# Two expert stages with accumulating stores, and a reordered last stage, of an eight-stage graph and expert kernel

**Profiler page.** One profiled execution on the slowest core, in us unless ns is written; L12 is line 12 of the kernel. 1 busy time (PEld: TensorE's weight loads), 2 busy tenths in 40 slices (PEclk: granted clock), 3 DMA queues, 4 the chain that ended last, 5 costly groups with the idle time before them and its releaser, 6 DMA issues.

```text
span 1293.2 us, 20096 instructions
## 1 busy us (share of the span) xinstructions
PE 1089.7 (84%) x6480; PEld 953.2 (74%) x6481; DVE 822.6 (64%) x1799; ACT 560.8 (43%) x911; POOL 418.7 (32%) x341
## 2 busy tenths in 40 slices
PE   5669997499999936895699997499989995888998
PEld 4548997388888835895477775489978984778886
DVE  7875565588888857775666664745554676554443
ACT  1123333177777724661465653433342343443110
POOL 2041331256777614523133332022302333061011
PEclk9969998599999976895799999799999997889999
DMA  8402833734444450607011112422114212041000
GB/s 303 161 12 94 328 110 94 252 110 134 128 132 134 133 163 20 260 7 244 25 47 43 49 41 68 140 68 87 35 65 171 73 35 102 1 123 32 25 33 29
DMA packets 63385, 132.94 MB, mean 103 GB/s; under 512 B 9638, under 2 KB 40508, under 8 KB 62548
## 3 DMA queue, kind: packets, MB, share of 16 engines
q1 hardware_dynamic: 47444, 90.49, 20.6%
q0 software_dynamic: 13024, 38.66, 9.9%
q10 hardware_dynamic: 2848, 2.88, 0.6%
HBM read 110.18 MB, written 21.83 MB: 102 GB/s over the span
## 4 chain that ended last, share of the span: by engine, by line
PE 60%; issue 17%; DVE 10%; DMA 5%; POOL 4%; ACT 2%; SPq 1%; POOLq 0%; DVEq 0%; ACTq 0%
PE psum L573 14%; PE psum L575 13%; PE psum L574 13%; PE psum L1553 7%; PE psum L752 3%; POOL probs L1070 3%; PE psum L1536 3%; PE psum L1177 2%; DVE normed L597 1%; PE psum L1514 1%; DMA x_rows<-normed 1%; PE psum L1529 1%; PE psum L1467 1%; POOL sorted_rows L2440 1%; PE psum L624 1%
## 5 line engine op out<-in xcount | busy, mean ns | idle before, releaser
L1070 POOL TENSOR_TENSOR probs<-probs,adj_rows 128x1354 f32<-128x1354 f32 x33 | 96.0, 2909 | 253.6 <-ACT probs L833 253.6
L970 DVE TENSOR_TENSOR pt_lo<-psum,pt_hi 128x512 fp32r<-128x512 f32 x132 | 81.0, 640 | 140.3 <-ACT pt_hi L863 140.2
L1778 DVE TENSOR_TENSOR w_up_lo<-expert_w,w_up_hi 128x1024 fp32r<-128x1024 f32 x116 | 140.3, 1225 | 42.1 <-ACT w_up_hi L1606 34.6
L573 PE MATMUL psum<-values_hi,pt_hi 128*128 128x256 f32 x484 | 141.9, 293 | 14.1 <-DVE pt_lo L970 14.0
L863 ACT CAST pt_hi<-psum 128x512 fp32r<-128x512 f32 x132 | 68.1, 551 | 183.3 <-PE psum L752 177.4
L1606 ACT CAST w_up_hi<-expert_w 128x1024 fp32r x116 | 121.4, 1048 | 47.0 <-DVE target_row L1768 27.0
L575 PE MATMUL psum<-values_hi,pt_lo 128*128 128x256 f32 x484 | 137.1, 283 | 0.0
L574 PE MATMUL psum<-values_lo,pt_hi 128*128 128x256 f32 x484 | 136.6, 282 | 0.0
L1553 PE MATMUL psum<-expert_w,ht_rest 128*128 x464 | 109.8, 379 | 0.8 <-ACT ht_rest L1637 0.8
L1886 POOL DMA_INDIRECT y_rows<-slot_y,target_row x58 | 57.3, 988 | 161.7 <-DVE slot_y L1817 113.7
L573 PE MATMUL psum<-w_up_hi,xt_hi 128*128 128x512 f32 x232 | 104.1, 449 | 0.8 <-issue 0.5
(11 more groups left out here) (409 smaller groups left out, 2939.4 us busy)
## 6 DMA issues: line engine op xcount, KB each, us to landing
adj_rows<-in_adj SPq DMA_DIRECT2D x30, 677.0 KB, 4.8
expert_w<-in_L_ffn_W SPq DMA_DIRECT2D x16, 1024.0 KB, 11.0
expert_w<-in_L_ffn_Wgu SPq DMA_DIRECT2D x8, 1024.0 KB, 9.1
adj_t_rows<-in_adj_t SPq DMA_DIRECT2D x10, 677.0 KB, 8.3
gathered<-y_rows SPq DMA_DIRECT2D x8, 512.0 KB, 5.7
expert_w<-in_L_ffn_Wd SPq DMA_DIRECT2D x8, 512.0 KB, 11.4
routed_raw<-in_f_routed_out SPq DMA_DIRECT2D x4, 1024.0 KB, 9.5
mask_dram<-mask_bias SPq DMA_DIRECT2D x10, 338.5 KB, 5.8
```

Source lines behind the costliest of these rows:

```text
L573: eng.matmul(o, lhs[0], rhs[0], start=start, stop=False)
L970: v.tensor_tensor(pt_lo[:, n_ % NPT, 0:w_ * P], psum[:, turn_bank(x, n_), 0:w_ * P], pt_hi[:, n_ % NPT, 0:w_ * P].bitcast(F32), ALU.subtra ...
L1070: ins = p.tensor_tensor(probs[:, r % NPROB, 0:N], probs[:, r % NPROB, 0:N], adj_rows[:, r % NADJ, :], ALU.mult)
L1778: v.tensor_tensor(up_lo_of[x][parity][:, :, cols], up_w[:, e, :, cols].rearrange("p o k n -> p (o k) n"), up_hi_of[x][parity][:, :, cols]. ...
```

**Old kernel.**

| | us |
|---|---|
| median of 3 runs | 1291.29 |
| lowest and highest of them | 1288.43, 1291.92 |
| the profiled execution | 1294.92 |
| its span, first to last instruction | 1293.2 |
| mean granted clock of TensorE, of full speed | 0.911 |

**Computes.**

```
x: [1354, 256]; adj: [1354, 1354] of 0 and 1
x = x + L0_gnn(ln(x), adj);  x = x + L0_ffn(ln(x))
x = x + L1_gnn(ln(x), adj);  x = x + L1_ffn(ln(x))
x = x + L2_gnn(ln(x), adj);  x = x + L2_ffn(ln(x))
x = x + L3_gnn(ln(x), adj);  x = x + L3_ffn(ln(x))

def L1_ffn(t):                     # 8 experts, 256 -> 1024 -> 256, the best two per row
    gates = softmax(t @ Wr + br); top_vals, top_idx = top_k(gates, 2); top_vals /= sum
    out = sum over e of combine[:, e] * (relu(t @ W1[e] + b1[e]) @ W2[e] + b2[e])
def L2_ffn(x):                     # 8 experts, 256 -> 2 x 512 (silu(g) * u) -> 256, the best two
    out = sum over e of comb[:, e] * ((silu(g) * u) @ Wd[e] + bd[e])
def L3_ffn(x):                     # shared branch, and two of four experts of one of two groups
    flat = layernorm(x) * ln_scale + ln_bias
    out_shared = swiglu(flat @ shared_in_w.T) @ shared_out_w.T + shared_out_b
    routed = cnt @ expert_out_bias + sum over e of comb[:, e] * (swiglu(flat @ expert_in_w.T) @ expert_out_weight[e].T)
    return out_shared + routed
```

**Change tried.** It does six things.

1. A slot's rows are multiplied by their gate at the read-out (`keep_y`). The gates of a slot come from one more one-hot product: POOL splits the gates into three bfloat16 parts, VectorE multiplies the slot's one-hot with each (638 columns, three times), TensorE adds 22 matmuls of 87 columns, VectorE reduces them to `slot_gate`. In L1_ffn ScalarE scales the down bias of each slot by the gates.
2. A store accumulates: the transfer adds its rows to rows of DRAM. `acc_rows` holds the residual before the stage's slots begin (11 stores on SP during L1_gnn and L2_gnn), `other_rows` zeros (13 stores of zeros for both on SP in L0_gnn). In L1_ffn all stores add into `acc_rows`, each waiting for the one before it to land; in L2_ffn the odd slots add into `other_rows`.
3. The last two slots (`LATE`) are not stored: VectorE builds a one-hot of their target rows, and TensorE multiplies it with the high and low part of the slot's rows, 4 matmuls of 256 columns per tile. VectorE adds this to the loaded sum. The loads (3 transfers, or 6 and an addition on POOL in L2_ffn) wait for store 26 alone. Statistics follow tile by tile.
4. Gathers and up biases run one slot further ahead in POOL's order. The normalized rows are stored from SP's queue, between the up and the down weights.
5. L2_gnn's attention weights are loaded and reduced at the start of L1_ffn.
6. In the last stage the shared bias becomes a ninth row of the count product; all six turns go first; the first hidden blocks stand around the gate chunks; sorted rows load in six pairs at once; their turns stand behind shared tiles 6 to 9; the routed weights' low parts are cut in quarters between other steps.

```diff
 def keep_y(k, parity, half):
...
+    by = slot_gate[:, k:k + 1] if isinstance(k, int) else slot_gate[:, bass.ds(k, 1)]
     if x == "L1_ffn":
-        ins = v.tensor_tensor(slot_y[:, parity, :], psum[:, 5, 0:D], bias_down[parity][:], ALU.add)
+        v.wait_ge(s.down_bias_scaled, k + 1)
+        ins = v.scalar_tensor_tensor(slot_y[:, parity, :], psum[:, 5, 0:D], by, bias_down[parity][:], ALU.mult, ALU.add)
     else:
-        ins = v.tensor_copy(slot_y[:, parity, :], psum[:, 5, 0:D])
+        ins = v.tensor_scalar(slot_y[:, parity, :], psum[:, 5, 0:D], by, None, ALU.mult)
...
 def store(k, parity):
-    p.indirect_dma_start(y_rows, bass.IndirectOffsetOnAxis(target_row[:, k:k + 1], 0), slot_y[:, parity, :], None)
+    if k == 0:
+        p.wait_ge(s.acc_stored, ACC_SET + begun["acc_stored"] + 16 * TILES)
+    elif x == "L1_ffn":
+        p.wait_ge(s.y_stored[1 - parity], begun["stored"][1 - parity] + 16 * ((k - 1) // 2 + 1))
+    p.indirect_dma_start(other_rows if x == "L2_ffn" and parity else acc_rows, ..., slot_y[:, parity, :], None,
+                         compute_op=ALU.add)
...
 for k in range(SLOTS):                      # POOL
-    load(k + 3); load_up_bias(k + 2); store(k); load_down_bias(k + 2)
+    load(k + 4); load_up_bias(k + 3); store(k) if k < STORED; load_down_bias(k + 2)
...
 # VectorE, after the last slot
-for c, (t0, w_) in enumerate(GROUPS): wait y_loaded; 4 x resid += gathered * gate; wait y_scaled; add; 4 x row_stats
+late_rest(0); keep_y(SLOTS - 1); late_rest(1)
+for c, (t0, w_) in enumerate(GROUPS):
+    v.wait_ge(y_loaded[c], ...)
+    if x == "L2_ffn": v.wait_ge(s.late_hot, begun["late_hot"] + LATE + c + 1)
+    for t in range(t0, t0 + w_):
+        v.wait_ge(s.y_ready, begun["y_ready"] + SLOTS + t + 1)
+        v.tensor_tensor(resid[:, t, :], psum[:, LATE_BANKS[t % 7], 0:D], resid[:, t, :], ALU.add)
+        if t > 0: row_stats(v, t - 1)
+        if t == 7: attention_lo(v) in L1_ffn; weights_lo(v, NEXT[x])
...
 def f_pool(p):
-    for t in range(TILES):
-        p.tensor_tensor(resid[:, t, :], resid[:, t, :], bias_rows[:], ALU.add).then_inc(s.bias_added, 1)
...
 # TensorE, last stage
-turn(0); turn(1); turn(2); chunk(0); turn(3); turn(4); chunk(1); turn(5); chunk(2)
-hidden_block(0, 0); logits(); hidden_block(0, 1 to 3); rank()
+turn(0 to 5); hidden_block(0, 0); chunk(0 to 2); hidden_block(0, 1); logits(); hidden_block(0, 2 to 3); rank()
...
 # VectorE, last stage
-weights(); shared(0); f_out_lo(v, 1); hidden_(2); shared(1); f_out_lo(v, 2); hidden_(3)
-split all sorted pairs; shared(2); shared(3); targets(); f_out_lo(v, 3); f_out_lo(v, 4); hidden_(NF)
+shared tile 0; weights(); shared tiles 1, 2; hidden_(2, with quarters of f_out_lo 1); tiles 3 to 5 with quarters of 2
+hidden_(3, with quarters of 2 and 3); tiles 6 to 10, a sorted pair's split behind each of 6 to 9 (two behind 8 and 9)
+targets(); f_out_lo(v, 4) in quarters; hidden_(NF)
```

More of the change, by code:

```diff
@@ L46 @@
 SLOTS = (2 * N + E * (P - 1)) // P
+LATE = 2
+STORED = SLOTS - LATE
 LAG = 2
@@ L1637, in keep_h, with scale_bias, step @@
                 a.copy(ht_rest[:], psum[:, 2 + NH_, :]).then_inc(s.ht_kept, 1)
-            def step(k, parity, first=False, last=False):
+            def scale_bias(k, parity, half):
+                a.wait_ge(s.down_bias_loaded[parity], (half + 1) * 16)
+                if isinstance(k, int) and k == 0:
+                    a.wait_ge(s.split_step, begun["split_step"] + SPLIT_STEPS["slot_gates"])
+                a.activation(bias_down[parity][:], bias_down[parity][:], ACT.Copy,
+                             scale=slot_gate[:, k:k + 1] if isinstance(k, int) else slot_gate[:, bass.ds(k, 1)]).then_inc(
+                    s.down_bias_scaled, 1)
+            def step(k, parity, half, first=False, last=False):
                 if not last:
                     keep_x(k + 1, 1 - parity)
+                if not first and x == "L1_ffn":
+                    scale_bias(k - 1, 1 - parity, half)
                 if x == "L2_ffn":
@@ new lines, in moe_pool @@
+            for k in (2, 3):
+                p.wait_ge(s.x_turned, begun["x_turned"] + k - 1)
+                load(k, k % 2)
+                if x == "L1_ffn" and k == 2:
+                    p.wait_ge(s.split_step, begun["split_step"] + SPLIT_STEPS["slot_gates"])
+                    load_down_bias(0)
+                    p.wait_ge(s.h_biased, 2)
+                    load_up_bias(2)
+            for k in range(SLOTS):
+                if k + 4 < SLOTS:
+                    p.wait_ge(s.x_turned, begun["x_turned"] + k + 3)
+                    load(k + 4, k % 2)
+                if x == "L1_ffn" and k + 3 < SLOTS:
+                    p.wait_ge(s.h_biased, 2 * k + 4)
+                    load_up_bias(k + 3)
+                if k < STORED:
+                    p.wait_ge(s.y_kept, begun["y_kept"] + k + 1)
+                    store(k, k % 2)
+                if x == "L1_ffn" and k + 2 < SLOTS:
+                    if k >= STORED:
+                        p.wait_ge(s.y_kept, begun["y_kept"] + k + 1)
@@ L2131, in shared @@
                     ins.then_inc(s.shared_ready, 1)
+                    for i in TURNS_BEHIND.get(t, ()):
+                        turn(F_TURNS + i)
             def counts_turned():
@@ L2517, in _ @@
                     load_router(sp, x)
-                    if x == "L2_ffn":
+                    if x == "L1_ffn":
+                        load_attention(sp)
+                    else:
                         load_biases(sp)
```

455 lines of the change are left out of this document (272 added, 183 removed).

**Outcome.** The edit saved 3.3% of the run time.

The changed kernel takes **1249.38 us** (median of 4 runs, 1244.65 to 1250.92). The kernel before took 1291.61 beside it (4 runs, 1288.43 to 1293.46). The ratio is 0.9669, with the interval 0.9637 to 0.9702: faster by some 42 us where 37 were forecast, at 1249 where 1254 was forecast. The profiled execution took 1250.92, its span is 1249.1 against 1293.2, and its mean granted clock 0.932 against 0.911.

A forecast was written before the change was run, and what follows sets the result against it. TensorE was taken to bound the slot loops, with waits at the expert stages' ends and in the last stage. The terms -12 - 7.5 - 0.8 + 0 - 17 gave -37, so 1254 us was predicted, range 1242 to 1271.

The forecast's parts named there:

- The end of L1_ffn: From L1_ffn's last read-out to the next stage: early-loaded sums and two unstored slots save 12 us (9 to 13).
- The term for the tiles: At L1_ffn's end, 11 tiles of add and statistics, at 0.42 and 0.35 each, take 8.5 us.
- The end of L2_ffn: After L2_ffn's last read-out: no load waits for the last store, POOL adds two arrays; saves 7.5 us (5 to 9).
- The open question: At L2_ffn's end: whether POOL's adds slow VectorE's; doubled adds would cost the 2.5 us down to -5.
- The starts: Starts of L1_ffn and L2_ffn: a removed wait for stored rows outweighs the gate products; -0.8 us (0 to -1.6).
- The loops: Slot loops of L1_ffn and L2_ffn: TensorE sets the pace and the edits fit idle time elsewhere; 0 us.
- rival A: L1_ffn's loop: chained adding stores become its clock, slower, 1305 us if each takes 9 us; chance 0.06.
- Rival B: L1_ffn's loop: POOL becomes the bound through dearer store issue; +8 us, 1262 at 0.3 over per slot; chance 0.12.
- The last stage: Last stage: removing POOL's bias adds and reordering work cuts TensorE's waits and saves 17 us (12 to 21).
- The four waits: TensorE's waits in the last stage: 7.8 for turned rows, 2.8 for resid, 4.3 for sorted rows, 4.2 for act_h.
- Rival C: Both expert-stage ends and the last stage give less, at their poor bounds: -26 us, 1265; chance 0.25.
- Rival D: Expert-stage ends: the sums' loads don't come early, so mainly the last stage counts; about 1266 us; chance 0.08.

The follow-up runs named there:

- Experiment 3: Changed kernel with POOL's copying and splitting of the biases in L2_ffn held until all rows are normalized; median 1246.77 us, ratio 0.9681 against the kernel before.
- experiment 11: Changed kernel with gathers three slots ahead instead of four and up biases two instead of three; median 1271.14 us, ratio 0.9856 against the kernel before.
- experiment 7: Changed kernel with the last stage's earlier order of turns, gate chunks and hidden blocks, without POOL's additions; median 1253.22 us, ratio 0.9711 against the kernel before.
- experiment 9: Changed kernel with the sorted rows' six turns, and their splits, each in one block instead of behind shared tiles 6 to 9; median 1252.33 us, ratio 0.9704.
- experiment 12: Changed kernel with one array of sums in L2_ffn, the bias split after the normalization, and tile 10 ahead of the splits; median 1240.04 us, ratio 0.9612.
- experiment 2: Changed kernel with one array of sums in L2_ffn too, each store waiting for the one before, no POOL adds; median 1241.66 us, ratio 0.9636.
- experiment 8: Changed kernel with the last stage's earlier order of turns and POOL's 11 additions (of zeros) both put back; median 1262.06 us, ratio 0.9789 against the kernel before.
- experiment 10: Changed kernel with VectorE working out the weights ahead of shared tile 0's addition in the last stage, as before; median 1248.6 us.
- experiment 1: Changed kernel with plain slot stores that don't add, so the sums are left out of the output; median 1249.14 us, ratio 0.9691 against the kernel before.
- experiment 4: Changed kernel with shared tile 10 added before VectorE splits the last two sorted pairs in the last stage; median 1246.95 us, ratio 0.9683.
- experiment 6: Changed kernel with POOL's 11 additions to the last stage's residual put back, of zeros; median 1250.17 us, ratio 0.9694 against the kernel before.

**Why the prediction held, and where its steps did not.**

**The end of L1_ffn** (forecast -12, measured -13.8). The mechanism is the forecast one: the sums are loaded before the last read-out, and the first add comes when the one-hot product does (forecast 468.5, measured 468.22). The term for the tiles was too large: add and statistics follow each other every 0.66, not 0.77. The old add of the earlier trace rows also multiplies: 1.67 for four and 1.27 for three in the same trace are 0.40 for one more, where the plain add of the change follows every 0.33. The statistics, 0.35 as a mean of four, follow every 0.33 in both.

**The end of L2_ffn** (-7.5, measured -7.7). Right, with the price that was taken from POOL's large additions: 2.25 for 1024 columns, where the two ends were 2.2 and 3.5. The open question was settled by the rows: VectorE's adds beside POOL take 0.41, as without it. By the Trainium skill, "SBUF — State Buffer", section "Who interferes with whom", a VectorE instruction with at most one SBUF input outside the 2-port modes does not contend with GpSimd, and these rows agree (one operand is in PSUM). The further 1.3 us that the prediction drew from this rule did not come, since VectorE waits for the first group (2.57) and for the projections' product at the end.

**The starts** (-0.8). The first read-out comes 1.0 (L2_ffn) and 1.8 (L1_ffn) earlier against the stage's start. The 1.8 can't be put down to the edits: in the experiments that leave this start alone the first read-out of L1_ffn comes 50.1 to 54.0 after it (54.2 before), with the clock that the last section shows. VectorE's wait of 1.60 for the stored rows went in L2_ffn, as forecast. What the forecast missed is a loss in the same place: VectorE fell some 0.9 behind POOL (from POOL's clearing of the bias rows to the first normalization are 2.78 us, 1.84 before), the last four of its 11 instructions now met POOL's bias split, and the normalization took 10.31 instead of 3.69. Experiment 3 shows this cause; it costs about 1.5.

**The loops** (0). The net was right and its reason was not. "The gathers one slot further ahead remove a wait that is nearly absent now" is the step that failed: experiment 11 shows that without them L2_ffn loses 21 us. The price of the adding store's issue was set at 1.0, the near end of its range, and is 1.6; the two errors cancel, because the further lead hides the dearer issue; that the 0 came true is luck. Each edit was costed against the kernel before, where neither matters; their worth lies in each other. The landing was set at 5 and is 3.8 where it is on record (experiments 7, 9, 11 and 12), so rival A's chain never came near 7.02; in L2_ffn, where experiments 2 and 12 chain the stores too, it fits into 5.68. (The 2.2 in the expectation of experiment 2 was misread: in the changed kernel's trace it counts only the plain transfers to and from that array.) The section of the Trainium skill that rival A names ("Collectives: The Full Stack", "The bandwidth ceiling: the fold count and why AG ≠ RS ≠ AR") gives the two source reads as the reason why ReduceScatter has half the rate of AllGather; the estimate of twice a median store was not reached here, 3.8 against 2.5 to 2.7 for a plain one. Rival B had the better price of issue, since 1.6 lies nearer to its 1.92 than to my 1.0, but POOL kept idle time ahead of its store and did not become the bound.

**The last stage** (-17, measured -22.1). The forecast for the waits was 15.9 of idle time (6.5 + 2.8 + 3.3 + 3.3), and 12.7 went. The four waits gave 14.8 of it, 1.1 less than forecast; the wait ahead of the counts grew by 2.2 and that for the first rows by 0.4. The longer wait for the counts was not foreseen: two splits ahead of tile 10's addition hold back the turns behind it. What was mis-sized is the clock: I gave it 1.1, for the one stretch of the earlier trace rows where it stood at 0.50, and the matmuls of the stage became cheaper by 9.3. Closing several waits in a row kept the engine busy, and the granted clock over the stretches to the last hidden block rose from 0.78 and 0.89 to 0.95 and 0.98. Experiments 8, 9 and 10 show the same from the other side: each brings waits back (7.4 for the turned rows in experiment 8, where the stage grows by 10.2), and in each the busy time of the stage rises by 2.5 for the same 937 matmuls. Added up, the three bring back 17.4 of the 22.1; the quarters of the low parts and the loading in pairs were not undone, so what these two gave is argued from the waits alone.

Rivals C and D did not occur: VectorE waits for no sums in L1_ffn, and both ends were shorter by what was forecast or more. One of their signs did show: in L2_ffn VectorE waits 2.57 for POOL's first group, and experiment 2, without POOL's adds, is 3.0 shorter there. The forecast's sum for this end had that group in it, so its size held all the same.

**What to carry to other kernels.**

Cost the edits of one change together as well as one by one: an edit that removes no wait of the old kernel may be what pays for its neighbour. A wait that goes takes more than its own length with it where TensorE's clock had fallen behind it, so price the matmuls of the stretch at the clock that the neighbouring stretches have. When a stage's start moves, look at which of VectorE and POOL now comes first: work "where POOL idles" is free only if it does not lie beside VectorE's.

**What the runs showed of the hardware.**

- **An indirect store that adds** costs 1.59 to 1.62 of issue against 0.99 for a plain one (experiment 1), and lands 3.8 after its issue (3.7 to 3.9, experiment 12) against 2.5 in the earlier trace rows and 2.7 in experiment 1. With adding stores every second gather of L2_ffn takes 1.93, with plain ones 0.97; it does so with one array of sums as with two. Why every second one stays open.
- **VectorE beside POOL** doesn't merely slow down: each normalizing instruction that met POOL lasted as long as POOL's own (2.77 beside 2.61, where one alone takes 0.41 and the next begins after 0.33), a cast 0.94 against 0.42, a subtraction of two SBUF operands 1.09 against 0.69, and an add with one operand in PSUM no longer than alone. The same page and section of the Trainium skill say of a VectorE instruction in a 2-port mode that whoever of it and GpSimd issues first has the shared ports for the whole instruction, and the other waits. The lengths in experiment 3 agree with such a wait; who issued first they don't settle, as the last pair shown begins 0.01 apart.
- **TensorE's clock at the start of a stage is not the same in every execution**, though nothing ahead of it was changed (experiments 7 and 8, with the higher clock here, edit only the last stage). This moves stages by some 3 us that no edit touches. The router's products of L1_ffn, first in the changed kernel, then in experiment 2 (start, length of 8):

```profile
221.75 1.71 PE L1508 MATMUL psum<-router_raw,mturned 128*128 128x8 f32 x8
```

```profile
221.01 1.05 PE L1504 MATMUL psum<-router_raw,mturned 128*128 128x8 f32 x8
```

The granted clock was 0.50 from 220.25 to 225.25, TensorE at 1.2 GHz, and 0.84 over the same part of the other (219.6 to 224.6), part of it at 2.4 GHz, after an idle stretch of 5.15 and 5.05 and the same 12 turns of the normalized rows. L1_ffn took 257.1 to 257.9 in three of the profiles (experiments 2, 7 and 8) and 260.6 to 262.6 in those of the change and of experiments 3, 4, 6, 9, 10 and 12, none of which edits its instructions. What decides it stays open. It is also the reason why each experiment above is read by the stage that it edits, and by the total only where that agrees.
